# A graph network in one kernel: another order of groups, list fetches at another place, a fused sum for one head

### What is the reference?

```python
x = layernorm(x + gin(x))                              # t = 0
x = layernorm(x + gat(relu(ln(gat(x, heads=4))), heads=1))   # t = 1, t = 2
x = layernorm(x + relu(gat(x, heads=4)))               # t = 3
x = layernorm(x + gat(x, heads=4))                     # t = 4
# gat: h = x @ W; e = leaky_relu(es[src] + ed[dst]); alpha = softmax of e over the edges of a node
#      out[dst] = sum of alpha * h[src], self loop included; + bias
```

### Which lines change?

For t = 0 to 3 the connected groups run 0 to 10, then 21 down to 11, then 22; for t = 4 the order stays 0 to 10, then 22 down to 11. `CHECK` stays three steps behind the last connected group of t = 0. Of the 280 list fetches 56 more are issued by POOL behind its last group of the first part (104 instead of 48 there, 176 instead of 232 in the second part). In the layer with one head (t = 2) the scaling and the sums of a group are done in pieces of 256 columns with the weight as a scalar of the instruction, and the residual is added in the first of them. SP loads residuals ahead of own rows in a step; the loads of a layer's first own rows come one step later, and those whose buffer was last scattered to the output up to two steps later.

```diff
 def schedule(CON, ISO, n_levels, FLY, LAG, OWN=4):
-    order = list(range(11)) + list(range(CON - 1, 10, -1))
+    orders = {t: list(range(11)) + list(range(CON - 2, 10, -1)) + [CON - 1] for t in range(4)}
+    orders[4] = list(range(11)) + list(range(CON - 1, 10, -1))
...
-        for g in order:
+        for g in orders[t]:
...
-def load_steps(units, lead, to_free, to_rows):
+def load_steps(units, lead, to_free, to_sent, to_rows):
...
-                    step = max(step, v.before.s + to_free)
+                    step = max(step, v.before.s + (min(to_sent, v.s - v.before.s) if v.before.t == 4 else to_free))
...
-                return 2 * max(0, g - MINE_TO - 3)
+                return 2 * max(0, g - MINE_TO - 3) + (56 if g == G - 1 else 0)
...
+        TO_ROWS, TO_SENT = 6, 7
-        load_at = load_steps(units, 3, TO_PRODUCT, TO_PRODUCT)
+        load_at = load_steps(units, 3, TO_PRODUCT, TO_SENT, TO_ROWS)
...
-            CHECK = con[0, 11].s + 3
+            CHECK = max(v.s for (t, g), v in con.items() if t == 0) + 3
...
+                        for v in residual_at.get(s, []):
+                            load_residual(v)
                         for v in load_at.get(s, []):
                             load(v)
-                        for v in residual_at.get(s, []):
-                            load_residual(v)
...
+                    def gathered_single(v):
+                        w = weight[v.w % 2]
+                        weights(v)
+                        x = res[v.r % RES]
+                        at_least(e, f"res_in{v.r % RES}", 16 * (v.r // RES + 1))
+                        for j in range(NB):
+                            o = own[v.b][:, j, 0:C]
+                            ins = stt(out=o, in0=o, scalar=w[:, j:j + 1], in1=x[:, j, :], op0=ALU.mult, op1=ALU.add)
+                            if j < NB - 1:
+                                go(ins)
+                        done(ins, "res_used")
+                        e.wait_ge(sem("res_used"), v.r + 1)
+                        settle()
+                        for k in range(v.levels):
+                            x = got[(v.job + k) % GOT]
+                            for j in range(NB):
+                                o = own[v.b][:, j, 0:C]
+                                at = (k + 1) * NB + j
+                                ins = stt(out=o, in0=x[:, j, 0:C], scalar=w[:, at:at + 1], in1=o, op0=ALU.mult, op1=ALU.add)
+                                if j < NB - 1:
+                                    go(ins)
+                            done(ins, "got_used")
+                            e.wait_ge(sem("got_used"), v.job + k + 1)
+                            settle()
...
+                        elif HEADS[v.t] == 1:
+                            gathered_single(v)
+                            return
                         else:
                             gathered(v)
```

More of the change, by code:

```diff
@@ L1240, in weigh, with weights @@
                                 top[:, 0:n].unsqueeze(1).to_broadcast([P, v.levels + 1, n]), ALU.subtract), "weighed")
-                    def gathered(v):
+                    def weights(v):
                         H = HEADS[v.t]
@@ L1263, in gathered @@
                                 total[:, 0:n].unsqueeze(1).to_broadcast([P, v.levels + 1, n]), ALU.mult))
+                    def gathered_single(v):
[22 more added lines that the diff above has]
+                            settle()
+                    def gathered(v):
+                        H = HEADS[v.t]
+                        n = H * NB
+                        w = weight[v.w % 2]
+                        weights(v)
                         o = own[v.b][:, :, 0:C]
```

### Where does the old version spend its time?

One profiled execution on the slowest core, in us unless ns is written; L12 is line 12 of the kernel. 1 busy time (PEld: TensorE's weight loads), 2 busy tenths in 40 slices (PEclk: granted clock), 3 DMA queues, 4 the chain that ended last, 5 costly groups with the idle time before them and its releaser, 6 DMA issues.

```text
span 5027.4 us, 54264 instructions
## 1 busy us (share of the span) xinstructions
PE 3593.6 (71%) x18056; PEld 2977.8 (59%) x18056; DVE 3208.1 (64%) x5976; ACT 2412.3 (48%) x5027; POOL 3222.3 (64%) x2666
## 2 busy tenths in 40 slices
PE   4999999889998795567568676777855767243351
PEld 4888888767887674456457554556644655133231
DVE  5876523223333983496696796894966987846764
ACT  1333333223332674477468554565654565442443
POOL 3226776877772877384783684864556735876887
PEclk9999999989999898789789888889977888676675
DMA  3233335555543885556464795776785775465553
GB/s 118 103 122 102 102 102 134 145 134 148 149 154 116 301 304 151 144 177 143 121 198 137 211 306 149 225 270 160 274 236 140 214 281 124 170 186 98 169 144 108
DMA packets 293699, 850.95 MB, mean 169 GB/s; under 512 B 61472, under 2 KB 171206, under 8 KB 238886
## 3 DMA queue, kind: packets, MB, share of 16 engines
q1 hardware_dynamic: 158278, 550.97, 29.7%
q0 software_dynamic: 129088, 292.36, 26.5%
q10 hardware_dynamic: 6048, 4.07, 0.3%
HBM read 520.08 MB, written 327.12 MB: 169 GB/s over the span
## 4 chain that ended last, share of the span: by engine, by line
POOL 25%; DVE 19%; PE 11%; issue 9%; DMA 3%; ACT 2%; POOLq 0%; SPq 0%; ACTq 0%; DVEq 0%
POOL f_got L1122 9%; POOL f_lists_buf L1143 6%; PE f_psum L1487 5%; POOL out L1133 4%; PE f_psum L1475 4%; DVE f_stats L1309 4%; POOL out L1137 3%; DVE f_got L1268 3%; DVE f_own L1271 3%; DVE f_own L1265 2%; POOL f_lists_buf L1122 2%; PE f_psum L1464 1%; DVE f_own L1298 1%; DMA f_res<-fast_x 1%; DVE f_own L1296 1%
## 5 line engine op out<-in xcount | busy, mean ns | idle before, releaser
L1122 POOL DMA_INDIRECT f_got<-fast_rows,f_pos x936 | 1142.6, 1221 | 568.8 <-issue 281.8
L1475 PE MATMUL f_psum<-f_WG,f_xTs 128*128 128x264 f32 x2944 | 816.4, 410 | 309.5 <-ACT f_xTs L1412 258.7
L1487 PE MATMUL f_psum<-f_WG,f_xTs 128*128 128x256 f32 x2496 | 683.6, 407 | 286.7 <-ACT f_xTs L1412 191.2
L1475 PEld LDWEIGHTS f_psum<-f_WG,f_xTs 128*128 128x128 f32 x2944 | 534.4, 202 | 452.1 <-ACT f_xTs L1412 276.9
L926 PE MATMUL f_psum<-f_xT,f_W 128*128 128x256 f32 x3136 | 723.2, 385 | 1.3 <-ACT f_xT L868 1.3
L936 PE MATMUL f_psum<-f_W,f_hid 128*128 128x256 f32 x3136 | 710.8, 380 | 8.3 <-DVE f_z L784 8.3
L1487 PEld LDWEIGHTS f_psum<-f_WG,f_xTs 128*128 128x128 f32 x2496 | 457.6, 204 | 397.8 <-ACT f_xTs L1412 205.1
L936 PEld LDWEIGHTS f_psum<-f_W,f_hid 128*128 128x128 f32 x3136 | 597.5, 191 | 89.9 <-issue 8.6
L926 PEld LDWEIGHTS f_psum<-f_xT,f_W 128*128 128x128 f32 x3136 | 591.1, 194 | 76.4 <-ACT f_xT L868 1.7
L509 POOL DMA_INDIRECT f_xg<-x,f_perm x392 | 393.2, 1003 | 347.9 <-PE f_psum L917 201.4
L784 DVE COPY f_z<-f_psum 128x512 f32<-128x512 f32 x196 | 134.1, 689 | 692.5 <-PE f_psum L936 688.8
(11 more groups left out here) (250 smaller groups left out, 5946.2 us busy)
## 6 DMA issues: line engine op xcount, KB each, us to landing
f_res<-fast_x SPq DMA_DIRECT2D x118, 1024.0 KB, 10.0
fast_rows<-f_row SPq DMA_DIRECT2D x92, 1056.0 KB, 5.5
f_own<-fast_rows SPq DMA_DIRECT2D x92, 1056.0 KB, 8.3
fast_x<-f_own SPq DMA_DIRECT2D x69, 1024.0 KB, 5.4
fast_x<-f_xg SPq DMA_DIRECT2D x49, 1024.0 KB, 6.2
fast_h<-f_z SPq DMA_DIRECT2D x49, 1024.0 KB, 4.3
f_iso<-fast_h SPq DMA_DIRECT2D x26, 1024.0 KB, 10.4
f_own<-fast_h SPq DMA_DIRECT2D x23, 1024.0 KB, 9.3
```

What stands on the lines that cost most here:

```text
L1122: landed(e.indirect_dma_start(got[n % GOT][:, j, :], None, rows_dram[v.t], by_index(pos[k][:, col:col + 1])), f"got_in{n % GOT}")
L1475: e.matmul(p[:, i * 512:i * 512 + RW], xT[n % 3][:, k, i * P:(i + 1) * P], WG[v.t + 1][:, k, :], start=(k == 0), stop=False)
L1487: e.matmul(p[:, at:at + C], xT[n % 3][:, k, i * P:(i + 1) * P], w, start=(k == 0), stop=False)
```

### How fast was the old version?

| what | value |
|---|---|
| time, median of 3 runs | 5030.9 us (5027.58 to 5032.73) |
| profiled execution, own time | 5029.2 us |
| its span | 5027.4 us |
| busy: PE, DVE, ACT, POOL | 3593.6, 3208.1, 2412.3, 3222.3 us |
| chain that ended last: POOL, DVE, PE | 25%, 19%, 11% of the span |
| list fetches in the second part (L1143) | 232, issued from 1615.1 to 2022.0 us |
| their busy time on POOL | 325.8 us, mean 1404 ns |
| window 1900 to 2025 us: DVE busy, POOL busy, DMA share | 35.47 us, 93.33 us, 0.43 |
| eight statistics pieces of 256 columns (L1309) on the chain | 2.72 us |

### What was expected?

No single engine bounds the second part; dependences between DVE, POOL and the transfers do. 5031 - 78 (list wait) - 25 (fused sum) - 15 (order) - 3 (residuals) = 4910 us, between 4845 and 4980 us.

### Faster or slower?

Faster: a run takes 2.8% less time than it did.

The changed kernel took 4894.89 us (median of 4 runs, 4880.14 to 4901.75) against 5030.96 us before (4 runs): ratio 0.9722, 95% interval [0.9709, 0.9735]. That is 136 us less; 4910 us was forecast.

The account below looks back on a forecast made before the run.

Parts of the forecast that it names:

- the fused sum: Layer with one head: sixteen 256-column pieces, 5.4 us against 9.1 us; DVE loses 108 us, a quarter counted, 25 us off.
- the list wait: First layer's end, second part: issuing 56 fetches earlier shortens DVE's serial 79.4 us wait for the last list; 78 us off.
- The new order: Six-level group moved to the end of three layers: mid-layer holes fall into the change of layer; net 15 us off.
- The rival: Layer ends become serial, some 60 us in each of three layers, giving 5108 us; chance of slower 0.04.
- Residuals ahead of loads: SP's loading order: residuals loaded before own rows, worth about 3 us.

### Why was the prediction right?

The time fell from 5031 to 4895 us where 4910 us was forecast. The main cause is the early issue of 56 list fetches, 60 us by two runs; the second is the fused sum for one head, 45 us. The direction and the main cause held. That the total came within 15 us is in part luck: the list wait was taken 18 us too large and the order 7 to 9 us, the fused sum 20 us too small, and some 20 us of the gain belong to no term that was tried alone.

**The list wait: 78 us forecast, 60 us measured. The main cause.** The prediction said that DVE stands still for 79.4 us at the end of the first layer until POOL has fetched the last list, that all gathers of the next layer come behind this, and that 56 of the fetches fit into 80.41 us in which POOL is idle at the end of the first part. With only the fetches moved, the kernel took 4970.08 us, 60 us less than before; with only the fetches put back it took 4954.26 us, 60 us more than the changed kernel. They did fit (8.02 us of the idle time are left), and DVE came to the check at 1943.75 us, near the 1945 us of the prediction. Mis-sized was the arrival of the last list. The prediction had the last fetch out near 1924 us. It left at 1945.1 us, since a fetch in the second part cost 1.87 us instead of 1.75 us: the mean of the kernel before held a cheap tail. The last 60 fetches, issued while DVE stood still waiting for them, took 1.29 us each, those beside a working DVE 1.85 us, and the change removed the tail. And the prediction had no time for the landing: DVE went on 11.8 us after the last issue had started, where it had been 3.2 us before, with the DMA engines nearly idle. So 13.2 us of the wait stayed. The first layer of the second part became 64 to 69 us shorter in the traces; the few us between that and the 60 us of the medians are no more than the start of the second part shifts from one execution to another (1614.5 to 1621.9 us).

**The fused sum: 25 us forecast, 45 us measured. The step that failed.** The prediction priced a piece of 256 columns like a statistics piece of one operand, at 0.34 us; with two operands and a weight it took 0.41 us, so that DVE lost 67 us of busy time in the layer with one head and not 108 us. It then counted a quarter of DVE's saving as lying on the path, without a row for that share. With the old sums put back the kernel took 4939.68 us, 45 us more than the changed one, some two thirds of DVE's saving. What was not seen at all is POOL: with the same 328 instructions it is busy 334.56 us in this layer instead of 439.37 us. An issue beside a two-operand pass of DVE (2048 columns, 2.3 us) mostly takes 2.02 us or more against 0.95 us, and 111 were so long before and 12 after. With the pieces halved to 128 columns, which give DVE 60 us of its busy time back and POOL 39 us, 26 us of the gain were gone. That is less than DVE's time alone would give in proportion (37 us) and more than POOL's (18 us), so both may lie behind the 45 us; that both do, and with what shares, is not shown.

**The new order: 15 us forecast, 6 to 8 us measured.** The six-level group comes last in its layer in the change. The prediction weighed the holes behind it in the middle of the layer against a later end of the layer. Both are there: holes of 57.74, 56.14 and 41.99 us of POOL vanished from t = 1, 2 and 3, and the time from a layer's last gather to the first of the next grew from 75, 71 and 110 us to 96, 130 and 125 us. With the old order put back and all else as changed the kernel took 4901.02 us, against 4894.89 and 4892.64 us in two sets of runs of the changed kernel; the intervals overlap, so the gain is not sure. By layers it is not a small effect but the sum of large ones: 18 and 41 us won in t = 1 and t = 3, 30 us or more lost in t = 2. The price taken for a later end, 27 us of level passes per layer, does not describe this: against the old order with the fused sum, the change of layer grew by 19, 44 and 15 us, and one step of the schedule moved into t = 2. The rival, that the layer ends become serial at some 60 us in each of three layers, did not come true: two layers became shorter, and t = 2 lost 30 to 38 us.

**Residuals ahead of loads: 3 us forecast.** Not tried alone. In t = 1 and t = 3, with the old order, it and the later loads moved 2.4 and 2.0 us. The parts that were measured one at a time, 60, 45 and 8 us, leave some 20 of the 136 us. With the old order, the fused sum and SP's changes together took 69 us off (4970.08 us with the early fetches alone, 4901.02 us with all but the order), so these 20 us may lie in SP's changes or in a fused sum that is worth more with the old order. No run tells these apart.

### What carries over to other kernels?

If an engine is idle until the others end a stage, and a later stage begins with its fetches, move as many as the idle time holds at their own issue cost; reckon the cost of the fetches that stay from a stretch in which the waiting engine still worked, since those issued during the wait may be the cheap ones; and add the time that the last of them takes to land beside busy transfers (11.8 us here instead of 3.2 us). When long two-operand passes on DVE run beside indirect transfers issued by GpSimd, count both engines: look at the issue's duration with and without the pass, since the same bytes in other pieces, or fewer passes, may free more of GpSimd than of DVE. Shorter is not always better: here pieces of 256 columns left the issues nearly alone and pieces of 128 did not. An order of work that helps in two stages can cost in a third: cut the trace at the same event of every stage before a whole-kernel difference near zero is called no effect.

### What did the runs show of the hardware that was not expected?

The issue of an indirect transfer by GpSimd takes 0.95 us while DVE works on one operand and mostly 2.02 us, up to 3.02 us, beside two-operand passes of 2048 columns (2.29 us), in step with the passes. In the layer with one head all 111 issues over 1.6 us of the kernel before overlap such a pass. The length of the pieces does not act as one might think. With 256 columns a piece took 0.41 us, and no issue that overlaps only such pieces exceeded 1.29 us. With 128 columns a piece took 0.27 us (124.5 us for 464), half the columns for two thirds of the time, and 24 issues that overlap no whole pass took 1.79 to 3.11 us. Why the shorter pieces hold the issues up longer is open. The list fetches show the same from the other side: 1.85 us apiece beside a working DVE, 1.29 us while it waited. The last of them took 3.2 us from the start of its issue until DVE went on with the DMA engines busy for a share of 0.13, and 11.8 us at 0.87.
